# The first moments and norms ahead of the bias columns in a one-core transformer kernel

## The edit

The bias columns are copied by DVE in step -2, after the norm-0 moments of chunks 0 and 1 and the norm-1 moments of chunk 0, instead of before the loop. ACT waits for them at its first QKV evacuation in step 0 instead of before the loop. In every step ACT applies norm 1 of chunk n + 1 ahead of norm 0 of chunk n + 3 instead of behind it; both are there in steps -1 to 4 only, so that it is norm 1 of chunk 0 ahead of norm 0 of chunk 2 in step -1, norm 1 of chunk 1 ahead of norm 0 of chunk 3 in step 0, and so on.

```diff
--- before.py
+++ after.py
@@ -660,6 +660,8 @@
                 slot, l = n % 2, n // NC
                 if i == 0:
                     after(act, s["ham_step"], OPS * (n - 1))
+                    if n == 0:
+                        act.wait_ge(s["bq_dve"], 1)
                 after(act, s["qkv_pe"], 6 * n + i + 1)
                 to = cosv[:, slot, j, e, :]
                 A(to, C[i % 2], ACT.Identity, scale=TURN, bias=bt[:, l, i:i + 1])
@@ -687,7 +689,6 @@
                             first_w[:, k].rearrange("p (h j d) -> p j h d", j=3, d=HD)[:, j], ACT.Copy)
             ins.then_inc(s["raw_act"], 1)
             act.wait_ge(s["zeroed"], 2)
-            act.wait_ge(s["bq_dve"], 1)
             def gelu(g, f):
                 if f == 0:
                     after(act, s["mp_pe"], 2 * g)
@@ -739,15 +740,14 @@
                     for i in range(2, 6):
                         evac(n, i)
                     carry(n)
-                if 0 <= n + 3 < NC:
-                    act.wait_ge(s["rs0_pool"], n + 4)
-                    norm(n + 3, 0, lambda t: xc[:, n + 3, t, :], "n0_act")
                 if on(n + 1):
                     after(act, s["rs1_pool"], n + 2)
                     after(act, s["t2_pe"], 2 * (n - 2))
                     after(act, s["t1_pe"], 2 * (n + 1))
                     norm(n + 1, 1, lambda t: xn[:, t, :], "n1_act")
-
+                if 0 <= n + 3 < NC:
+                    act.wait_ge(s["rs0_pool"], n + 4)
+                    norm(n + 3, 0, lambda t: xc[:, n + 3, t, :], "n0_act")
                 if on(n - 3):
                     for f in range(FC // 2):
                         gelu(n - 3, f)
@@ -1031,9 +1031,11 @@
                 V.memset(ones[p:p + 1, p // 64, :], 1.0)
             dve.drain()
             V.tensor_copy(sel[:, :, :], ones)
-            dve.wait_ge(s["bq_pe"], 1)
-            V.tensor_scalar(bt[:, :, :].rearrange("p l i -> p (l i)"), acc[:, 0, 0:6 * L], TURN, 0.25, ALU.mult, ALU.add)
-            V.tensor_copy(bq[:, :, :].rearrange("p l i -> p (l i)"), acc[:, 0, 0:6 * L]).then_inc(s["bq_dve"], 1)
+            def bias_columns():
+
+                dve.wait_ge(s["bq_pe"], 1)
+                V.tensor_scalar(bt[:, :, :].rearrange("p l i -> p (l i)"), acc[:, 0, 0:6 * L], TURN, 0.25, ALU.mult, ALU.add)
+                V.tensor_copy(bq[:, :, :].rearrange("p l i -> p (l i)"), acc[:, 0, 0:6 * L]).then_inc(s["bq_dve"], 1)
 
             def bias_rows():
 
@@ -1132,6 +1134,8 @@
                 if on(n + 2):
                     after(dve, s["n0_act"], min(n + 3, NC))
                     stats(n + 2, 1)
+                if n == -2:
+                    bias_columns()
                 frac(n, 0)
                 splits = on(n - 3) and n % NC == 3
```

## The computation

```python
def _layer(x, p):                                     # 4 of them, L0_attn
    ln1w, ln1b, aw, ab, pw, pb, ln2w, ln2b, fw, fb, mw, mb = p
    x = x + _attention(_layernorm(x, ln1w, ln1b), aw, ab, pw, pb)
    h = _layernorm(x, ln2w, ln2b)
    h = jax.nn.gelu(h @ fw + fb, approximate=False) @ mw + mb
    return x + h

def _attention(x, aw, ab, pw, pb):
    qkv = (x @ aw + ab).reshape(B, S, H, 3 * HD)
    q, k, v = jnp.split(qkv, 3, axis=-1)
    qk = _hamilton(_to_quaternion(q), _to_quaternion(k))
    qkv_p = _hamilton(qk, _to_quaternion(v))
    f = jnp.fft.fftn(qkv_p.astype(jnp.complex64), axes=(-3, -2))
    out = jnp.fft.ifftn(f * _spectral_filter(S), axes=(-3, -2)).real
    a = out[..., 0] * (1.0 + 0.1 * _modulation(S))
    return a.reshape(B, S, E) @ pw + pb

x = L0_attn_x
x = x + _L0_attn_ref(_layernorm(x, axis=-1), ...)
x = x + _L0_ffn_ref(_layernorm(x, axis=-1), ...)
x = x + _L1_attn_ref(_layernorm(x, axis=-1), ...)
x = x + _L1_ffn_ref(_layernorm(x, axis=-1), ...)
```

## Baseline

| | before |
|---|---|
| time, median of 3 runs | 2437.56 us (2436.23 to 2441.09) |
| profiled execution, its time | 2438.85 us |
| its span | 2437.0 us |
| PE busy | 2160.6 us (89%) |
| DVE busy | 1679.3 us (69%) |
| POOL busy | 1463.6 us (60%) |
| ACT busy | 1266.1 us (52%) |

### Its profile

The page is one execution under the profiler, slowest core; times in us unless marked ns, Lnnn a source line. Parts: engine busy times, 40 slices in busy tenths (PEclk is TensorE's granted clock), DMA queues, the critical chain, the costliest instruction groups (busy, mean ns, idle before and its releaser), DMA issues. The chain is left out here.

```text
span 2437.0 us, 30114 instructions
## 1 busy us (share of the span) xinstructions
PE 2160.6 (89%) x8896; PEld 1573.9 (65%) x8897; DVE 1679.3 (69%) x2812; ACT 1266.1 (52%) x2187; POOL 1463.6 (60%) x1133
## 2 busy tenths in 40 slices
PE   4567999999999999999999999889269998499997
PEld 2235677667767767776776677678248887266765
DVE  3688898898889888988988998864235665222222
ACT  4445566665566666656665665444135664133332
POOL 2776778876877886787787778745324655211111
PEclk9669999999999999999999999999579999699999
DMA  5221112112111212111122111131322111611110
GB/s 153 92 67 35 38 41 74 35 43 73 58 35 57 61 35 78 39 57 36 56 61 70 44 41 55 44 119 68 68 91 92 61 51 63 209 50 46 51 50 23
DMA packets 113320, 153.62 MB, mean 63 GB/s; under 512 B 31468, under 2 KB 70144, under 8 KB 112641
## 3 DMA queue, kind: packets, MB, share of 16 engines
q1 hardware_dynamic: 104352, 126.18, 17.1%
q0 software_dynamic: 8704, 25.28, 2.9%
q10 hardware_dynamic: 128, 0.53, 0.1%
HBM read 82.37 MB, written 25.56 MB: 44 GB/s over the span
## 5 line engine op out<-in xcount | busy, mean ns | idle before, releaser
L547 PE MATMUL bank<-mp_w,hid 128*128 128x256 f32 x2048 | 453.3, 379 | 0.0
L464 PE MATMUL bank<-xt,at_w 128*128 128x512 f32 x768 | 379.8, 634 | 56.0 <-DVE cosv L990 53.4
L547 PEld LDWEIGHTS bank<-mp_w,hid 128*128 128x128 f32 x2048 | 389.6, 190 | 54.6
L1124 DVE TENSOR_TENSOR double<-double,tu 128x1024 f32<-128x1024 f32 x320 | 391.7, 1224 | 15.3 <-DVE double L1124 1.8
L464 PEld LDWEIGHTS bank<-xt,at_w 128*128 128x128 f32 x768 | 148.8, 201 | 244.8 <-issue 144.3
L665 ACT ACTIVATE cosv<-bank,bt 128x512 f32<-128x512 f32 x192 | 130.7, 681 | 310.1 <-PE bank L464 297.3
L696 ACT ACTIVATE hid<-bank,fcb 128x512 f32<-128x512 f32 x256 | 173.0, 688 | 139.5 <-PE bank L527 139.1
L525 PE MATMUL bank<-xt_hi,fc_hi 128*128 128x512 f32 x512 | 215.9, 422 | 20.1 <-ACT hid L696 13.3
L1808 POOL DMA_INDIRECT out<-last,toki x39 | 38.1, 977 | 274.8 <-DVE last L1990 258.5
L527 PE MATMUL bank<-xt_hi,fc_lo 128*128 128x512 f32 x512 | 200.9, 392 | 0.0
L526 PE MATMUL bank<-xt_lo,fc_hi 128*128 128x512 f32 x512 | 200.5, 392 | 0.0
(11 more groups left out here) (233 smaller groups left out, 4792.0 us busy)
## 6 DMA issues: line engine op xcount, KB each, us to landing
rol<-ring SPq DMA_DIRECT2D x96, 448.0 KB, 3.5
filt<-c_filter SPq DMA_DIRECT2D x32, 512.0 KB, 3.8
w_all<-L_ffn_W SPq DMA_DIRECT2D x8, 1024.0 KB, 6.8
w_all<-L_ffn_W POOLq DMA_DIRECT2D x8, 1024.0 KB, 7.7
rol<-ring SPq DMA_DIRECT2D x192, 32.0 KB, 3.0
in<-order SPq DMA_DIRECT2D x39, 130.0 KB, 2.1
last<-order SPq DMA_DIRECT2D x39, 129.0 KB, 2.1
last<-order SPq DMA_DIRECT2D x39, 128.0 KB, 2.1
```

The source lines that it names most:

```text
L464: mm = pe.matmul(C[i % 2], at_w[:, k, j, P * e:P * e + P], xt1[:, k, :], start=(k == 0), stop=(k == EH - 1))
L547: mm = pe.matmul(D[b][:, t * E:(t + 1) * E], hid[:, f, at:at + P], mp_w[:, f, :], start=False, stop=(t == 1 and f == FC - 1))
L1124: V.tensor_tensor(o, i0, i1, f).then_inc(s["ham_step"], 1)
```

## On the chip

The edit saved 0.53% of the run time.

The changed kernel took 2424.04 us (median of 6, 2422.36 to 2429.61) where the kernel before took 2436.89 us beside it: ratio 0.9947, 95% interval 0.9937 to 0.9957, so 12.9 us less. Beside the kernel before on another occasion it took 2425.44 us against 2437.64 us, ratio 0.9955, interval 0.9942 to 0.9969: 11.0 us less by the ratio, 12.2 us by the medians. The forecast was 2425.5 us.

The account below looks back on a forecast made before the run. The start is bound by a serial chain of dependent stages, with nothing full. 11.4 us at the copy and 2.06 us from the norms, together 13.4, less 1.5 for the bias rows, give -12 us: 2425.5 us, range 2421 to 2432.

Parts of the forecast that it names:

- a chain of DVE moments, POOL's reciprocal root and ACT's norm: Start of the kernel: chunk 0's transposes and QKV matmuls wait for this serial chain; DVE waits 18.21 us for bias columns.
- The copy of the first transposed chunk: ACT's copy in the start, 39.57 us in the kernel before, would start near 28.2 us, 11.4 us earlier.
- The exchange of the norms: Stage after the start: chunk 1's second norm no longer stands behind chunk 3's first norm, saving 2.06 us.
- the new chain behind the columns: After the columns, near 22.0 us: chunk 2's moments 1.9 us, POOL 2.2, first norm 2.07, then the copy near 28.2.
- The hold by the bias rows: Start, DVE: bias rows land perhaps near 30 us, holding back two moments and the first QKV evacuation; loss 1.5 us.
- Everything shifts as one: From DVE's wait for the back weights, 73.18 us before, everything shifts together; the lead reaches the end nearly whole.
- The other side: First stages: earlier start keeps TensorE at its lower clock longer, costing more than 12 us: 2443 us; slower 0.03.

## Afterwards

### Why the prediction was right

**Where the start was bound.** The prediction said that nothing is full in the start and that chunk 0 waits for a chain of DVE moments, POOL's reciprocal root and ACT's norm, which in turn waits for the bias columns. So it was: DVE had idled 18.21 us for the columns; in the changed kernel, where only the landing of the first chunk holds its moments, they start at 4.41 us. The Trainium skill, "TensorE: Matmul & The Clock Gate", section "Architectural detail: the array is 16× 32×32, not 1× 128×128", calls ACT and DVE strict first-in first-out queues. The trace of the old kernel agrees for DVE: nothing behind its wait for the columns ran before 21.7 us, though the input of the first chunk, sent for at 0.75 us, had landed 3.5 us later.

**The main cause.** The copy of the first transposed chunk was forecast at 28.2 us and started at 27.95 instead of 39.57, 11.6 us earlier. This lead is the main cause of the 12.9 us. With ACT held up for 14.4 us in front of just this copy, and all else of the change kept, the copy came 2.8 us later than in the old kernel, the last attention step was 3.0 us behind the old one's, and the time was 2442.1 us beside the old one's 2439.2 us (ratio 1.0007, 0.9998 to 1.0017): nothing of the gain was left. The exchange of the norms in step 0 adds 2.0 us to the lead, and between there and step 5 about as much was lost again against the trace of the old kernel, 1 us of it in the composition of the back weights; with the columns moved alone, without that exchange, the loss stayed: 8.9 us of lead fell to 7.2.

**How it was sized.** The prediction took the new chain behind the columns (moments 1.9 us, POOL 2.2 us, chunk 2's norm 2.07 us) and got 28.2; this part of the sum was right to 0.3 us. The prediction put the exchange of the norms at 2.06 us in step 0, and with the norms exchanged alone the lead grew by 2.0 us there, from 3.1 us at the end of chunk 0's evacuations to 5.1 us at the transposes of chunk 1. The exchange also has 3.3 us of the 11.6 us in step -1: alone in the old kernel it brought the copy from 39.57 to 36.24 and took 3.7 us off the time, while the moved columns alone brought it to 31.27 and took 9.5 us off (0.9961, 0.9945 to 0.9976). The prediction's sum holds both, as it reckoned the changed order; only the share of each part was not told apart. What the sum lacks is a term for TensorE. The composition of the back weights, 32 matmuls, took 8.01 us in the old kernel at a mean granted clock of 0.88 and 9.05 and 8.68 us in the two traces of the changed kernel, at 0.78 and 0.81. In the traces of the other changed programs it took 8.76 to 9.19 us. So about 1 us went here, against a single trace of the old kernel.

**The hold by the bias rows.** The prediction said that they land near 30 us and hold back DVE's first QKV evacuation, at a cost of 1.5 us. They landed at 29.8, and the evacuation came 10.2 us earlier where the copy came 11.6 us earlier, 1.4 us lost. By the end of chunk 0's evacuations the loss was 2.3 us in one trace of the changed kernel and 0.4 us in the other, so the 1.5 us were right at the first evacuation and not a fixed price behind it. With the bias rows moved behind the evacuations the first evacuation came 1.56 us earlier, at 35.28 us. Whether this reaches the end is open: side by side the two took 2425.15 and 2425.44 us, with executions of one program 3 to 5 us apart.

**Everything shifts as one.** The prediction let everything shift as one from the copy of the back weights on. That holds from the end of step 5's QKV evacuations to those of the last attention step: there every trace of every kernel took between 1233.0 and 1233.7 us. It does not hold ahead of and behind this stretch. Two traces of the same changed program were 10.2 and 12.6 us ahead at the copy of the back weights, 10.1 and 12.9 us at the last attention step, and 9.2 and 14.8 us at the end. In the start the difference comes mostly from TensorE's granted clock: around 37 us the same eight QKV matmuls took 5.30 us in one trace, most of them at 1.2 GHz, and 3.70 us in the other, at 2.4 GHz.

The clock also moves the lead for a while inside the attention steps, without lasting effect. Step 11, in which the MLP weights of the second layer are folded and split, took 52.53 us in the trace of the old kernel and 50.85 us in the changed kernel's, and in step 27, which does this for the fourth layer, it was the other way round. Windows of TensorE over these two steps, first in the old kernel's trace and then in the changed kernel's, granted clock third from the end:

```profile
540.64:593.17 52.53, 52.05 (x214) 0.94 0.27 81
```

```profile
530.94:581.79 50.85, 50.37 (x214) 0.97 0.29 84
```

```profile
1300.66:1351.53 50.87, 50.38 (x214) 0.97 0.27 83
```

```profile
1289.14:1341.68 52.54, 52.06 (x214) 0.94 0.27 81
```

Each is worth 1.7 us with the same 214 matmuls, once for the changed kernel and once against it. The third such step is 19. In each of the eight traces exactly one of the three, 11, 19 or 27, took 52.5 us and the other two 50.8 to 50.9 us, so by the last attention step this cancels in every comparison, and a lead read between them can be 1.7 us off. The Trainium skill, "TensorE: Matmul & The Clock Gate", section "What's actually happening", says that the gate's window is free-running and does not start with the kernel, so that one kernel can run a different number of slow matmuls each time. The two traces of one program are in line with it, 4 matmuls from 37.4 to 40.8 us in the one and 8 in the other; that this is the reason here is not shown, as the bias rows also landed 0.4 us apart. So the forecast of 12 us had its large terms right, and that the measured 12.9 and 11.0 us (12.9 and 12.2 by the medians) came so near it is in part luck: one trace of the changed kernel was 10.1 us ahead at the last attention step and the other 12.9.

**The other side.** The prediction's rival was that the earlier start would keep TensorE at its lower clock long enough to cost over 12 us. The lower clock did come, at 37.4 us in one of two traces, and cost 1.6 us there, and for longer during the composition of the back weights, about 1 us. Nothing near 12 us was seen.

**What stays open.** The parts behind the attention steps moved the lead further, from 10.1 to 9.2 us in one trace of the changed kernel, from 12.9 to 14.8 in the other, and from 7.1 to 2.7 in the kernel with the columns alone. Over all eight traces these parts took 895.1 to 901.5 us, 897.2 in the old kernel's. Which of their waits did so was not tried.

### What to carry to other kernels

Before the first steady stage, look in the timeline for an engine that idles on something which its next useful work does not need: here DVE stood 18.2 us at a small copy that was first used over 20 us later, and since all stages behind it depend on each other, what was won there came off the end. Put each wait at the first use, and in an in-order queue put the instruction that feeds the next engine ahead of those that only prepare later steps; here that exchange alone was worth 3.7 us (1.5 to 6.1). Where the time wanders by 5 to 7 us between executions of one program, follow the lead through the trace at fixed points and don't judge it by one time or at one point.

### What was not expected of the hardware

Two executions of one program on the same inputs differed in TensorE's granted clock at the same place: 0.50 in the one and 1.00 in the other from 37.4 to 40.8 us, 5.30 against 3.70 us for eight matmuls. An idle 2.18 us stood before the one, 1.49 us before the other. And of the three attention steps in which a new layer's MLP weights are split (11, 19 and 27), exactly one took 52.5 us instead of 50.9 in each of the eight traces, at a granted clock of 0.94 instead of 0.97: step 11 in the old kernel's, step 27 in two and step 19 in the other five.
